# Rows of negated maxima issued from POOL instead of SP in a two-layer attention kernel

## The edit

The row transfers leave SP's list.

The six calls in SP's list that waited for POOL's split of a group and issued its three row transfers are taken out for each layer. POOL now issues the same three transfers itself, right behind its wait for the last step of the split. In layer 1 it first waits until layer 0's second products of that batch are done. Sizes, addresses and semaphores of the transfers stay, as do the waits of TensorE for them.

```diff
             send(1, 0, parts0)
-            def neg_rows(g):
-                sp.wait_ge(S["neg_split"], g + 1)
-                b, h0 = g // NG, g % NG * GH
-                for i in range(PARTS):
-                    dst = QS0[b][PROD + i:PROD + i + 1, h0:h0 + GH, :].rearrange("p h (n t) -> p (h n) t", t=P)
-                    sp.dma_start(dst, negT[0:GH * NT, g % 2, i, :]).then_inc(S["neg_rows"][g % 2], 16)
-
-            neg_rows(0)
             fetch(1, 0, slice(0, H), S["stacks_in"][1])
-            neg_rows(1)
             for b in range(B):
                 load(wdn[:, b, :], one(a["down"], prof[b]).rearrange("s h o -> (s h) o"), S["ld_c0"])
...
-            neg_rows(2)
...
-            neg_rows(3)
...
-            for g in range(4, G):
-                neg_rows(g)
...
-            def landmark_rows(g):
-                sp.wait_ge(S["n_split"], g + 1)
-                b, h0 = g // NG, g % NG * GH
-                for i in range(PARTS):
-                    dst = QS1[b][PROD + i:PROD + i + 1, h0:h0 + GH, :].rearrange("p h (n t) -> p (h n) t", t=P)
-                    sp.dma_start(dst, negT[0:20, g % 2, i, :]).then_inc(S["n_rows"][g % 2], 16)
 
             send(0, 1, parts1)
             sp.wait_ge(S["st_ps"], UN * NG)
             fetch(0, 1, slice(0, GH), S["first_heads"])
             fetch(0, 1, slice(GH, H), S["stacks_in"][0])
-            for g in range(2):
-                landmark_rows(g)
             send(1, 1, parts1)
             sp.wait_ge(S["st_ps"], UN * G)
             fetch(1, 1, slice(0, GH), S["first_heads"])
-            landmark_rows(2)
             fetch(1, 1, slice(GH, H), S["stacks_in"][1])
-            landmark_rows(3)
...
-            for g in range(4, G):
-                landmark_rows(g)
...
                 g_.tensor_tensor(part[2], left, part[1], ALU.subtract).then_inc(done, 1)
                 pool.wait_ge(done, g + 1)
+                b, h0 = g // NG, g % NG * GH
+                if before:
+                    pool.wait_ge(S["st_ps"], UN * NG * (b + 1))
+                for i in range(PARTS):
+                    dst = (QS1 if before else QS0)[b][PROD + i:PROD + i + 1, h0:h0 + GH, :].rearrange("p h (n t) -> p (h n) t", t=P)
+                    g_.dma_start(dst, part[i]).then_inc(sent[g % 2], 16)
```

## What the kernel has to compute

```python
# layer 0 (2 batches, 16 heads, 512 queries and keys, head dimension 8)
attn = softmax(einsum('bhqd,bhkd->bhqk', q, k) / sqrt(hd), axis=-1)
out = einsum('bhqk,bhkd->bhqd', attn, v)
# layer 1 (landmarks are means of 4 neighbouring rows)
kernel_1 = softmax(einsum('bhld,bhmd->bhlm', Q, K_lm), axis=-1)
kernel_2 = softmax(einsum('bhmd,bhnd->bhmn', Q_lm, K_lm), axis=-1)
kernel_3 = softmax(einsum('bhmd,bhld->bhml', Q_lm, K), axis=-1)
X = matmul(matmul(kernel_1, _iterative_inv(kernel_2)), matmul(kernel_3, V))
# then in each layer
x = x + attention(condition(x))
x = x + ffn(adapter(x))
```

## The kernel as it stood

| what | us or share |
|---|---|
| median of three runs | 539.64 (539.45 to 544.88) |
| span of the profiled execution (its rows are in its own microseconds) | 542.7 |
| PE busy | 442.5, 82% |
| DVE busy | 349.2, 64% |
| ACT busy | 262.2, 48% |
| POOL busy | 126.9, 23% |
| the chain that ended last, by engine | PE 44%, DVE 15%, ACT 13%, issue 8%, DMA 6%, SPq 2%, POOL 0% |
| transfers QS<-negT of layer 0 | 24 of 4.0 KB, 1.7 from issue to landing |
| transfers QS<-negT of layer 1 | 24 of 5.0 KB |

### Its profile

One profiled execution on the slowest core, in us unless ns is written; L12 is line 12 of the kernel. 1 busy time (PEld: TensorE's weight loads), 2 busy tenths in 40 slices (PEclk: granted clock), 3 DMA queues, 4 the chain that ended last, 5 costly groups with the idle time before them and its releaser, 6 DMA issues.

```text
span 542.7 us, 7768 instructions
## 1 busy us (share of the span) xinstructions
PE 442.5 (82%) x2675; PEld 252.2 (46%) x2675; DVE 349.2 (64%) x770; ACT 262.2 (48%) x549; POOL 126.9 (23%) x137
## 2 busy tenths in 40 slices
PE   3679799998889988598768777788778897788896
PEld 1312223242225735444334566667657585673444
DVE  1988678878434546547747247867778668876652
ACT  1402567767775454156526445545545545543230
POOL 6101111111100000017213124534435423440000
PEclk9955889999999999897959889999999889988889
DMA  5485524000010006504750000000000000000000
GB/s 167 119 196 121 118 38 120 2 1 3 19 36 0 2 1 192 123 2 132 159 97 3 3 1 0 1 1 1 1 0 1 1 2 1 0 1 1 1 19 19
DMA packets 27380, 23.18 MB, mean 43 GB/s; under 512 B 13926, under 2 KB 25598, under 8 KB 26766
## 3 DMA queue, kind: packets, MB, share of 16 engines
q1 hardware_dynamic: 27342, 22.70, 17.1%
HBM read 17.23 MB, written 5.24 MB: 41 GB/s over the span
## 4 chain that ended last, share of the span: by engine, by line
PE 44%; DVE 15%; ACT 13%; issue 8%; DMA 6%; SPq 2%; POOL 0%; ACTq 0%; DVEq 0%
DVE late L1440 9%; PE ps L483 6%; DMA KS<-parts_layer 5%; PE ps L473 4%; PE ps L936 4%; ACT late L1753 3%; PE ps L453 3%; ACT late L1749 3%; PE ps L924 3%; PE ps L902 2%; PE ps L885 2%; PE ps L705 2%; PE ps L887 2%; ACT PT L1711 1%; PE ps L615 1%
## 5 line engine op out<-in xcount | busy, mean ns | idle before, releaser
L1440 DVE SCALAR_TENSOR_TENSOR late<-late 128x272 f32<-128x272 f32 x96 | 82.4, 894 | 38.3 <-ACT late L1753 38.2
L1890 POOL TENSOR_TENSOR late<-late 128x544 f32<-128x544 f32 x48 | 71.5, 1490 | 110.3 <-ACT late L1753 108.4
L1613 ACT ACTIVATE PT<-ps 128x512 f32<-128x512 f32 x128 | 70.0, 601 | 56.1 <-PE ps L473 55.8
L1047 DVE TENSOR_REDUCE negm<-ps 128x1 f32<-128x512 f32 x128 | 81.2, 681 | 22.4 <-PE ps L453 22.2
L936 PE MATMUL ps<-late 128*128 128x136 f32 x384 | 62.2, 297 | 29.1 <-DVE late L1440 28.8
L936 PEld LDWEIGHTS ps<-late 128*128 128x128 f32 x384 | 49.8, 191 | 45.1 <-DVE late L1440 44.9
L453 PE MATMUL ps<-KS,QS 72*128 72x512 bf16 x128 | 57.4, 456 | 8.6 <-DMA KS<-parts_layer 8.4
L924 PE MATMUL ps<-late 128*128 128x136 f32 x384 | 54.2, 299 | 1.9 <-ACT late L1739 1.9
L924 PEld LDWEIGHTS ps<-late 128*128 128x128 f32 x384 | 52.2, 208 | 4.4 <-issue 2.6
L473 PE MATMUL ps<-QS,KS 75*128 75x512 bf16 x128 | 50.3, 407 | 4.5 <-DMA QS<-negT 2.8
L1711 ACT ACTIVATE PT<-ps 128x512 f32<-128x512 f32 x32 | 19.5, 611 | 46.2 <-PE ps L840 46.2
(11 more groups left out here) (241 smaller groups left out, 676.8 us busy)
## 6 DMA issues: line engine op xcount, KB each, us to landing
QS<-parts_layer SPq DMA_DIRECT2D x6, 360.0 KB
KS<-parts_layer SPq DMA_DIRECT2D x6, 360.0 KB
parts_layer<-early SPq DMA_DIRECT2D x16, 128.0 KB, 2.8
parts_layer<-QS SPq DMA_DIRECT2D x8, 160.0 KB, 1.8
parts_layer<-early SPq DMA_DIRECT2D x8, 160.0 KB, 1.9
QS<-parts_layer SPq DMA_DIRECT2D x3, 384.0 KB
KS<-parts_layer SPq DMA_DIRECT2D x3, 384.0 KB
QS<-parts_layer SPq DMA_DIRECT2D x3, 288.0 KB
```

The lines of the kernel that those rows point to most:

```text
L1047: v.tensor_reduce(negm[:, g % 2, u:u + 1], bank(m % 3), AX.X, ALU.max, negate=True).then_inc(S["smax_done"], 1)
L1440: v.scalar_tensor_tensor(out=two_heads(Db[:, s], k), in0=two_heads(W, k), scalar=7 * C2, in1=two_heads(W2[:, s], k), op0=ALU.mult, op1=ALU ...
L1613: f(PT[:, k % 2 * 4 + n % GH, :], bank(3 + n % 3), ACT.Exp, scale=MAPS).then_inc(S["exp_done"], 1)
L1890: g_.tensor_tensor(Fb[:, n % 2], Fb[:, n % 2], W2[:, n % 2], ALU.subtract).then_inc(S["f_ready"], 1)
```

## Measured

Run time went up by 0.92%.

| | before | after |
|---|---|---|
| median, us (20 runs each) | 540.31 | 547.03 |
| ratio to the kernel before | 1 | 1.0092, 95% interval 1.0062 to 1.0122 |
| span of the profiled execution, us | 542.7 | 544.6 |

The changed kernel is slower by 0.92%, which is 5.0 us of 540.3. The ratio leaves out disturbed executions, over 1.5% above the fastest of their kernel, which are six of 20 after and none before, while the medians of all lie 6.7 us (1.2%) apart. The profiled execution of before is one of its longer ones (544.88 us): from 430 us to its end the granted clock is 0.92, against 1.00 in that of after.

What follows compares the result with a forecast made beforehand. The prediction took TensorE to bound layer 0's attention, with SP's list delaying it in both layers. Its terms, -1.9 + 2.4 + 0.9 + 2.2 = +3.6 us, gave about 543.5 us, range 536 to 551.

Steps and rivals of the forecast that it cites:

- Group 0: Layer 0's attention, first group: its rows, issued by POOL, would be some 0.9 us late for TensorE.
- Steady groups: Layer 0's attention, groups 2 to 7: rows issued by POOL about 0.4 us late each, 2.4 us together.
- Group 1: Layer 0's attention: rows issued by POOL would land at about 61.6 instead of 63.6 us, giving 1.9 us back.
- Layer 1: Batch 1's stacks: POOL's issues delay parts, sends and first fetch, 2.7 us; about 0.5 comes back; net 2.2 us lost.

## Looking back

### Why the prediction had the size but not the cause

**The main cause.** The changed kernel is 0.92% slower (interval 0.62 to 1.22%) because the wait for group 0's split, which stood in SP's list ahead of the fetch of batch 1's stacks, also held that fetch back. With the wait gone SP issues 2.3 MB at 41.98 us, POOL issues group 0's rows beside it at 43.30, and they land after 8.6 to 12.1 us, not 1.7. TensorE stands for 9.9 us. Moving those rows behind the fetch in SP's list, with nothing issued by POOL and no weight load out yet, cost 1.67% (0.92 to 2.43%) and a wait of 12.9 us; letting SP's fetch wait for the rows brought POOL's transfers to 1.5 to 1.7 us. In the changed kernel weight loads follow the fetch from 44.91 us; no run separates their share of the 9.9 us.

**Group 0: the step that failed.** The prediction put it at 0.9 us late, "by a like margin" to the steady groups: it costed POOL's issue, and not what else the removed wait ordered. It read the list for what stood ahead of the rows, as at group 1, and not for what stood behind them. The term was 9.9 us.

**Steady groups.** The prediction had groups 2 to 7 late by 0.4 us each, 2.4 us together: three issues of 0.9 us on POOL and 1.7 us to the landing are 4.4 us, and it read 4.03 us from the split to the product that needs the rows. No steady group waited. POOL's issue was mis-sized: it took 0.51 us, and SP's median of 0.59 was nearer than the 0.9 assumed. The sum also counted one issue too many: the time to landing runs from the start of an issue, so only two issues lie ahead of the last landing. The rows of group 3 landed about 2.8 us behind the split's end (0.29 us to the first issue, 1.0 for two issues, 1.5 to the landing). At 0.9 us per issue and 1.7 to the landing it would be 3.8 us by an estimate from the same rows, still inside 4.03. And only groups 2 to 4 have so little room: in the kernel before it is 5.5 to 7.4 us for groups 5 to 7.

**Group 1.** The prediction gave 1.9 us back, with a landing of 1.7 us after POOL's issue, as if only SP's list had made these rows late. But in the kernel before they landed 4.2 to 4.6 us after their issue, with the fetch in flight. In the changed kernel the whole wait of 2.78 us went, because the stall ahead of it moved group 1 back: its rows were issued at 67.59 us instead of 57.23, and landed in 2.2 to 2.4 us. When the stall was prevented by holding the fetch alone, group 1's rows took 7.3 to 8.0 us beside fetch and loads, TensorE waited 5.5 us there, and the kernel stayed at 1.0075 (0.9988 to 1.0161).

**Layer 1.** The prediction had 2.2 us lost. POOL's three issues did delay the cutting of batch 1's stacks, by 1.8 us behind the split, and counted from the first down product of layer 0's feed-forward part the first part of the fetch went out 2.2 us later; but the second part followed the first 2.8 us sooner and so went out 0.6 us earlier. The wait changed its name, from 8.4 us for stacks to 0.8 us for stacks and 4.9 us for rows beside the fetch. Over the stretch from that product to layer 1's inverse nothing was lost, 140.1 us before and 140.0 after: the waits for stacks and rows fell from 14.4 to 11.8 us, and TensorE's busy time rose by the same 2.6 us at a granted clock of 0.87 against 0.89. Layer 1's part of the change alone measured 0.9934 (0.9857 to 1.0012).

**The sum.** The prediction's -1.9 + 2.4 + 0.9 + 2.2 = +3.6 us (543.2 us from the 539.64 it started from, not 543.5) was near the measured 5.0 us by luck: two losses that did not come made room for one that was not seen. By waits for rows layer 0 lost 9.9 - 2.8 = 7.1 us. Its first down product came 8.3 us later in the changed kernel's trace and 5.0 us later with layer 0's part of the change alone, which has the same wait of 9.9 us and measured 1.10% (0.46 to 1.73%). These two traces differ in the granted clock. Behind a wait of 1.23 us for ScalarE the first stood at the lower of the two levels, 1.2 GHz (0.50), from 138 to 150 us, and behind the same wait the other stayed at 2.4 GHz (1.00). From the end of the stall to the down products TensorE was busy 121.0 us in the first and 117.5 in the other. So single traces do not resolve 2 us, and what is left between 7.1 us and the 5.0 us of the ratio (3.3 to 6.6; 6.7 between the medians of all executions) is not settled. With the fetch made to wait for group 0's rows and the loads for group 1's, all rows still from POOL, the kernel was at 1.0024 (0.9977 to 1.0070), and the medians of all executions were 0.7% apart. That leaves open whether POOL's issues cost up to 0.7% besides.

**Shared DMA engines.** Rows on POOL's own queue landed in 8.6 to 12.1 us beside the fetch, against 1.5 to 1.7 us when it was held back. The Trainium skill, page "DMA: Bandwidth & Descriptors", section "Issuing engines are not separate DMA queues", says that transfers issued from different engines run on the same 16 DMA engines and interleave. The trace agrees: a second queue did not take the rows out of the fetch's way.

### What to carry to other kernels

A wait in an in-order list of transfers orders everything behind it: before taking one out, ask what it was holding back, and what that will collide with once it is free. A small transfer on which the bottleneck engine waits wants to be issued ahead of bulk that is needed later; a queue of its own did not replace that order. When a forecast comes out near the measured time, check its terms one by one against the trace: here all four of them were off.

### What the runs showed of the hardware

A queue of its own helped at most in part: beside the fetch the rows landed 8.6 to 12.1 us after POOL's issue, and 13.8 to 14.1 us after SP's issue behind it on the same queue, in one trace each. With nothing else in flight a row transfer of layer 0 from POOL landed 1.5 to 1.7 us after the start of its issue and one from SP in 1.6 to 1.8. POOL's issue was the shorter, 0.51 us against 0.59 in layer 0 and 0.72 in layer 1, with 0.29 us between the split and the first of three. A wait of TensorE was followed by the lower level of its granted clock in one execution and not in another: behind the same 1.23 us for ScalarE it stood at 0.50 from 138 to 150 us in the changed kernel's trace, and at 1.00 with layer 0's part of the change alone.
